# Pair scores in a ring of 42 members instead of 43, with six members scored through scaled weights

## The chip, the cores and the metric

The kernel runs on one core of a Trainium2 chip. The time is device time in microseconds (us) of one launch. Three runs of the kernel before gave a median of 784.16 us.

## The reference

For each of 512 groups of 48 members, every member has a vector of 256 numbers (a row of `person_embed`). Every one of the 1128 pairs of a group gets an elementwise product `e`, a hidden layer of 30 units, a gate, and a softmax over the pairs:

```python
v = person_embed[group]                       # 512 x 48 x 256
iu, ju = np.triu_indices(48, k=1)             # 1128 pairs
e = v[:, iu, :] * v[:, ju, :]
h = sigmoid(einsum('bpd,dh->bph', e, W1) + b1)
a = sigmoid(einsum('bph,ho->bpo', h, W2) + b2)[..., 0]
second = einsum('bpd,bp,d->b', e, softmax(a, axis=1), p)
return sigmoid(sum(first_embed[group]) + second) * 2 - 1
```

## The kernel before

The groups are worked in 128 quads of four groups. A row of 256 numbers is cut into two halves of 128 (`c`), which lie on the 128 partitions, so a quad has `U` = 8 units (2 halves x 4 groups), each of them a row of 48 members.

**One quad.** GpSimd (POOL) gathers table rows by indirect DMA into `gathered` (three tiles of 128 rows for two quads: `gather_even`, `gather_odd`). TensorE transposes them into PSUM (`members`, `transpose_quad`). ScalarE copies them to SBUF as `ringed` (`ring_quad`): 48 members and then a repeat of the first members of the ring, so that the ring can be read past its end.

**Two ways to score a pair.** The first `XH` = 5 members (the "heads") are scored against all later members without making products: their vectors scale the weights (`scaled`, 62 ScalarE instructions for each block of 8 quads, `scale_weights`, L672), and TensorE multiplies these scaled weights by the ring itself (`make_member_scores`, L545: 5 heads x 2 halves x 4 groups = 80 matmuls of 43 to 47 columns). The other `RN` = 43 members form a ring: their 903 pairs are 21 rows of 43 products, row k being the ring times itself turned by k. VectorE makes the first 11 rows and then 4 or 5 more (`products`, L453, reading `members` in PSUM and `ringed` in SBUF), POOL makes the 5 or 6 rows that are left (`multiply`, L331); the tables `ROWS_DVE` and `ROWS_DVE_LAST` give VectorE's share by quad. TensorE scores the products in two halves (`make_scores`, L533: 16 matmuls of 452 columns each).

**Heads.** Blocks of 8 quads hold 32 groups, so 5 x 32 = 160 head rows: POOL gathers them for each block in a tile of 128 rows and one of 32 (`gather_heads`, L321), TensorE transposes them in four pieces (L527) during four quads of a block, and ScalarE copies them to `heads` (L718). The indices come from `raw_heads`, loaded by SP's queue.

**Order on the engines.** TensorE, for quad q: score half 0 (needs VectorE's first 11 rows), gates of quad q-1 (needs ScalarE's `hidden`), then, when VectorE is through with quad q, the transposes of quad q+2; then, when POOL is through with quad q, score half 1, the member scores, and a transpose of heads. ScalarE: ring copies of quad q+2, tanh over the ring's scores of q (L712), tanh over the member scores (L714), copy of heads, gates' tanh in each fourth quad (L724), then 7 or 8 scalings for the next block (10 or 11 in block 0, whose own 62 scalings come before and in quads 0 and 1). VectorE and POOL start quad q when its ring copy is made and score half 1 of quad q-2 is done (`pairs` has two buffers). SP's queue writes sums and gates to HBM and reads them back at the end for the softmax.

## Time and profile before

| | |
|---|---|
| median of three runs | 784.16 us (782.77 to 785.37) |
| the profiled execution: its time, its span | 781.03 us, 779.3 us |
| TensorE (PE) | busy 741.8 us, 95% |
| VectorE (DVE) | busy 758.1 us, 97% |
| ScalarE (ACT) | busy 625.3 us, 80% |
| GpSimd (POOL) | busy 713.8 us, 92% |
| mean granted TensorE clock | 0.99 |
| first and last group of products of VectorE start | 11.9 and 764.0 us |

Busy shares say which engines are near their limit, not which one sets the pace: TensorE's matmuls overlap, and POOL's issuing of DMAs is only partly counted. Lines such as L453 are lines of the kernel's text.

### The profile page before, as it was taken

Reading aid. Unit: us, or ns where it says so; the run is one execution under the profiler, and the core shown is the slowest. Engines: PE = TensorE matmul, PEld = TensorE weight load, DVE = VectorE, ACT = ScalarE, POOL = GpSimd, SP = SyncE. Lnnn points to the kernel's source line nnn. Section 1 sums busy time; section 2 is a strip of 40 time slices with the busy share of each in tenths; the row PEclk is TensorE's granted clock in tenths of the full one; section 3 lists DMA queues with packets and bytes.
Section 4 is the critical chain, followed back from the end, with each engine's and each line's share of the span. In section 5 each row is a group of like instructions: output and inputs, shape, how many; then the busy total and the mean of one; then the engine's idle time right before and its main releaser. Section 6 shows DMA issues by size and latency. Waiting matters only on the chain.

```text
span 779.3 us, 39593 instructions
## 1 busy us (share of the span) xinstructions
PE 741.8 (95%) x17928; PEld 412.9 (53%) x17928; DVE 758.1 (97%) x316; ACT 625.3 (80%) x1675; POOL 713.8 (92%) x370
## 2 busy tenths in 40 slices
PE   4899999999999999999999999999999999999897
PEld 1455555555564555555555565555555555555454
DVE  6999999899999999989999999999989999999997
ACT  3999888788887878778887887878878887888544
POOL 6999999999999999999999999999999999999985
PEclk9999999999999999999999999999999999999999
DMA  4222222222232322322222232322322222222622
GB/s 49 49 46 45 48 45 50 45 43 45 50 54 36 57 45 39 50 50 44 46 49 44 46 57 37 48 48 41 53 45 49 46 47 46 45 51 39 177 77 60
DMA packets 25160, 39.75 MB, mean 51 GB/s; under 512 B 16348, under 2 KB 16592, under 8 KB 24992
## 3 DMA queue, kind: packets, MB, share of 16 engines
q0 software_dynamic: 10496, 28.02, 22.6%
q1 hardware_dynamic: 14136, 9.19, 4.3%
q8 instruction: 141, 2.31, 1.2%
q14 instruction: 27, 0.22, 0.1%
q10 hardware_dynamic: 360, 0.00, 0.0%
HBM read 32.64 MB, written 4.48 MB: 48 GB/s over the span
## 4 chain that ended last, share of the span: by engine, by line
POOL 48%; issue 42%; PE 3%; DMA 3%; ACT 2%; SPq 1%; DVE 0%; DVEq 0%; POOLq 0%; ACTq 0%
POOL pairs L331 23%; POOL gathered L306 22%; POOL heads_rows L321 4%; PE score L533 2%; DMA gathered<-in_table_dram,person_idx 1%; DMA scaled<-sum_rows 1%; SPq L289 1%; ACT scaled L672 1%; PE members L521 1%; DMA gathered<-in_table_dram,soon_idx 1%; PE by_member L545 1%; DMA raw_soon<-in_r_group_dram 0%; ACT hidden L712 0%; DMA gate_rows<-gates 0%; SPq L280 0%
## 5 line engine op out<-in xcount | busy, mean ns | idle before, releaser
L453 DVE TENSOR_TENSOR pairs<-members,ringed 128x3784 f32<-128x3784 f32 (+3 forms) x256 | 740.0, 2966 | 11.0 <-PE score L533 9.6
L331 POOL TENSOR_TENSOR pairs<-ringed 128x1720 f32<-128x1720 f32 (+1 forms) x128 | 488.4, 3815 | 5.7 <-ACT ringed L663 1.9
L533 PE MATMUL score<-pairs,weights 128*32 128x452 f32 x4096 | 454.1, 555 | 16.0 <-POOL pairs L331 14.2
L672 ACT ACTIVATE scaled<-heads,weights 128x160 f32<-128x160 f32 (+1 forms) x992 | 362.2, 558 | 0.0
L712 ACT ACTIVATE hidden<-score,bias 128x904 f32<-128x904 f32 x127 | 129.2, 1017 | 115.4 <-PE score L533 113.9
L306 POOL DMA_INDIRECT gathered<-in_table_dram,person_idx x186 | 180.7, 971 | 38.6 <-issue 38.6
L533 PEld LDWEIGHTS score<-pairs,weights 128*32 128x32 f32 x4096 | 121.8, 109 | 154.7 <-issue 121.8
L545 PEld LDWEIGHTS by_member<-ringed,scaled 128*32 128x32 f32 x10240 | 132.4, 111 | 69.1 <-issue 65.3
L545 PE MATMUL by_member<-ringed,scaled 128*32 128x47 f32 (+3 forms) x10240 | 133.9, 205 | 1.4 <-ACT scaled L672 1.2
L521 PE MATMUL members<-ident,gathered 128*128 128x128 f32 (+1 forms) x512 | 128.1, 302 | 6.4 <-DMA gathered<-in_table_dram,person_idx 3.6
L557 PEld LDWEIGHTS gates_of<-hidden,gate_w 128*32 128x32 f32 x2976 | 81.0, 109 | 54.1 <-issue 41.5
L521 PEld LDWEIGHTS members<-ident,gathered 128*128 128x128 f32 (+1 forms) x512 | 70.6, 138 | 66.8 <-issue 9.2
L557 PE MATMUL gates_of<-hidden,gate_w 128*32 128x94 f32 x2976 | 89.2, 244 | 0.0
L662 ACT COPY ringed<-members 128x384 f32<-128x384 f32 x128 | 67.2, 525 | 13.1 <-PE members L521 13.1
L714 ACT ACTIVATE hidden<-by_member,bias 128x225 f32<-128x225 f32 x127 | 56.7, 447 | 5.0 <-PE by_member L545 2.7
L321 POOL DMA_INDIRECT heads_rows<-in_table_dram,heads_idx x32 | 30.8, 964 | 9.8 <-issue 9.1
L663 ACT COPY ringed<-members 128x168 f32<-128x168 f32 x128 | 39.3, 307 | 0.0
L657 ACT COPY firsts_table<-gathered 128x6 f32<-128x6 f32 x64 | 14.9, 233 | 6.0 <-PE members L521 6.0
L527 PE MATMUL by_member<-ident,heads_rows 128*128 128x128 f32 x64 | 18.7, 296 | 0.7 <-DMA heads_rows<-in_table_dram,heads_idx 0.7
L724 ACT ACTIVATE gates<-gates_of,bias 128x376 f32<-128x376 f32 x31 | 18.0, 581 | 0.0
L718 ACT COPY heads<-by_member 128x128 f32<-128x128 f32 (+1 forms) x60 | 13.2, 221 | 0.0
L527 PEld LDWEIGHTS by_member<-ident,heads_rows 128*128 128x128 f32 x64 | 9.0, 140 | 5.0 <-DMA heads_rows<-in_table_dram,heads_idx 1.1
(85 smaller groups left out, 55.9 us busy)
## 6 DMA issues: line engine op xcount, KB each, us to landing
gate_rows<-gates SPq DMA_DIRECT2D x372, 5.9 KB
gathered<-in_table_dram,person_idx POOLq DMA_INDIRECT x186, 3.5
sum_rows<-hidden SPq DMA_DIRECT2D x124, 17.6 KB
scaled<-gate_rows SPq DMA_DIRECT2D x1, 1692.0 KB
scaled<-sum_rows SPq DMA_DIRECT2D x1, 1692.0 KB
heads_rows<-in_table_dram,heads_idx POOLq DMA_INDIRECT x32, 3.7
scaled<-gate_rows SPq DMA_DIRECT2D x1, 493.5 KB, 3.8
scaled<-sum_rows SPq DMA_DIRECT2D x1, 493.5 KB, 5.6
```

The source lines that it names most:

```text
L306: nc.gpsimd.indirect_dma_start(gathered[:, o % 2, j, :], None, table[:, :], bass.IndirectOffsetOnAxis(ap=idx, axis=0)).then_inc(done[o % 2 ...
L321: nc.gpsimd.indirect_dma_start(heads_rows[0:rows, block % 2, j, :], None, table[:, :], bass.IndirectOffsetOnAxis(ap=heads_idx[0:rows, j, b ...
L331: nc.gpsimd.tensor_tensor(rows_of(quad, k0, ROWS + 1 - k0), repeated(ringed[:, quad % STEP, :, XH:G], ROWS + 1 - k0), ring_from(quad, k0, ...
L453: nc.vector.tensor_tensor(rows_of(quad, k0, nk), repeated(here[:, :, XH:G], nk), ring_from(quad, k0, nk), ALU.mult).then_inc(done, 1)
L521: last = nc.tensor.transpose(members[:, quad % 2, c * QB * G + col:c * QB * G + col + p1 - p0], gathered[p0:p1, slot, j, c * P:(c + 1) * P ...
L533: last = nc.tensor.matmul(score[CT * t:CT * (t + 1), quad % 2, s, 0:BANK], weights[:, c, :], pairs[:, quad % 2, c, t, s * BANK:(s + 1) * B ...
L545: last = nc.tensor.matmul(by_member[CT * t:CT * (t + 1), col:col + G - 1 - a], scaled_w[:, block % 2, c, a * BG + QB * at + t, :], ringed[ ...
L557: nc.tensor.matmul(gates_of[CT * j:CT * (j + 1), at:at + QUARTER], gate_w[:, s, :], hidden[:, quad % 2, pair:pair + QUARTER], start=(s == ...
L662: nc.scalar.copy(ringed[:, quad % STEP, :, 0:G], here)
L672: last = nc.scalar.activation(to, by, ACT.Copy, scale=weights[:, c, h:h + 1])
L712: nc.scalar.activation(by_ring, score[:, slot, :, 0:BANK], ACT.Tanh, bias=bias1[:, :]).then_inc(s_read, 1)
L714: last = nc.scalar.activation(here[:, 0:MEMBER], by_member[:, 0:MEMBER], ACT.Tanh, bias=bias1[:, :])
```

## The change

Six heads are scored through scaled weights instead of five. The ring has 42 members, which is an even number: 861 pairs are 20 rows of 42 and half a row (21 products of members that lie opposite each other), which VectorE makes in an instruction of its own between its two others. The 192 head rows of a block are a tile of 128 (members 0 to 3) and 64 (members 4 and 5); the 64 of two blocks are gathered together in one indirect DMA of 128 rows. Their indices are loaded by four DMAs on ScalarE's queue, ahead of its other loads. A head's matmul now has 42 to 47 columns (96 of them for a quad), a score matmul 431 columns, and a scaling 192 elements for each partition.

```diff
-    XH = 5
+    XH = 6
     RN = G - XH
     ROWS = (RN - 1) // 2
-    RINGED = ROWS * RN
+    HALF = RN // 2
+    RINGED = ROWS * RN + HALF
     BANK = (RINGED + 1) // 2
...
+    REST = HEAD_ROWS - P
+    PACK = P // REST
...
-    ROWS_DVE = (16, 16, 16, 16, 15, 16, 15, 16)
-    ROWS_DVE_LAST = (15, 15, 15, 14)
+    ROWS_DVE = (15, 15, 15, 16, 15, 15, 15, 15)
+    ROWS_DVE_LAST = (15, 14, 14, 13)
...
                 def load_heads(k0, k1, done):
-                    for a in range(XH):
-                        j, row = divmod(a * BG, P)
-                        sp.dma_start(raw_heads[row:row + BG, j, k0:k1], by_block[a, :, k0:k1],
+
+                    for a in range(QB):
+                        sp.dma_start(raw_heads[a * BG:(a + 1) * BG, 0, k0:k1], by_block[a, :, k0:k1],
...
+                def gather_rest(n):
+
+                    nc.gpsimd.indirect_dma_start(
+                        heads_rows[:, n % 2, 1, :], None, table[:, :],
+                        bass.IndirectOffsetOnAxis(ap=heads_idx[:, 1, n:n + 1], axis=0)
+                    ).then_inc(s_gath_rest[n % 2], 16)
...
-                    if at in (2, 3) and block + 2 < BLOCKS:
-                        gather_heads(block + 2, at - 2)
+                    if at == 2 and block + 2 < BLOCKS:
+                        gather_heads(block + 2)
+                    if at == 3 and block + 2 < BLOCKS and (block + 2) % PACK == 0:
+                        gather_rest((block + 2) // PACK)
...
+                    nc.vector.tensor_tensor(rows_of(quad, 1, ROWS_FIRST), repeated(here[:, :, XH:G], ROWS_FIRST),
+                                            ring_from(quad, 1, ROWS_FIRST), ALU.mult).then_inc(s_first_rows, 1)
+                    half = pairs[:, quad % 2, :, :, ROWS * RN:RINGED].rearrange("p c b i -> p (c b) i")
+                    nc.vector.tensor_tensor(half, here[:, :, XH:XH + HALF],
+                                            ringed[:, quad % STEP, :, XH + HALF:G], ALU.mult)
+                    k0, nk = 1 + ROWS_FIRST, rows_dve(quad) - ROWS_FIRST
+                    nc.vector.tensor_tensor(rows_of(quad, k0, nk), repeated(here[:, :, XH:G], nk),
+                                            ring_from(quad, k0, nk), ALU.mult).then_inc(s_edve, 1)
...
+                for k in range(PACK):
+                    for a in range(QB, XH):
+                        row = k * REST + (a - QB) * BG
+                        nc.scalar.dma_start(raw_heads[row:row + BG, 1, 0:BLOCKS // PACK], by_pack[k, a, :, :],
+                                            allow_slow_non_contiguous=True).then_inc(s_raw_heads, 16)
```

## Rows read from the trace of the kernel before

**Rows 1.** The page's costliest group: busy, mean ns of one | idle before, releaser
```profile
L453 DVE TENSOR_TENSOR pairs<-members,ringed 128x3784 f32<-128x3784 f32 (+3 forms) x256 | 740.0, 2966 | 11.0 <-PE score L533 9.6
```
**Rows 2.** Groups by line and shape, whole span: busy us, mean ns | idle before
```profile
L453 DVE TENSOR_TENSOR pairs<-members,ringed 128x3784 f32<-128x3784 f32 x128 | 523.7, 4091 | 11.0 <-PE score L533 9.6 <-ACT ringed L663 1.0
...
L331 POOL TENSOR_TENSOR pairs<-ringed 128x1720 f32<-128x1720 f32 x94 | 339.4, 3611 | 3.5 <-ACT ringed L663 1.9
L453 DVE TENSOR_TENSOR pairs<-members,ringed 128x1720 f32<-128x1720 f32 x94 | 182.1, 1937 | 0.0
L306 POOL DMA_INDIRECT gathered<-in_table_dram,person_idx x186 | 180.7, 971 | 38.6 <-issue 38.6
L331 POOL TENSOR_TENSOR pairs<-ringed 128x2064 f32<-128x2064 f32 x33 | 143.9, 4359 | 1.0 <-PE score L533 0.4
...
L672 ACT ACTIVATE scaled<-heads,weights 128x160 f32<-128x160 f32 x930 | 343.7, 562 | 0.0
...
L453 DVE TENSOR_TENSOR pairs<-members,ringed 128x1376 f32<-128x1376 f32 x33 | 52.2, 1580 | 0.0
...
L321 POOL DMA_INDIRECT heads_rows<-in_table_dram,heads_idx x32 | 30.8, 964 | 9.8 <-issue 9.1 <-PE score L533 0.6
L672 ACT ACTIVATE scaled<-heads,weights 128x120 f32<-128x120 f32 x62 | 18.5, 505 | 0.0
```
**Rows 3.** Who waited for whom, whole span: us in total, times, longest us
```profile
ACT hidden L712 <- PE score L533: 113.9, 119, 4.0
...
PEld score L533 <- POOL pairs L331: 15.7, 11, 1.6
...
DVE pairs L453 <- PE score L533: 9.6, 14, 2.0
...
PEld gates_of L557 <- ACT hidden L714: 7.7, 21, 0.7
```
**Rows 4.** Timeline of POOL, two products eight quads apart: start us, us
```profile
183.89 4.39 POOL L331 TENSOR_TENSOR pairs<-ringed 128x2064 f32<-128x2064 f32 x1
...
231.07 4.32 POOL L331 TENSOR_TENSOR pairs<-ringed 128x2064 f32<-128x2064 f32 x1
```
**Rows 5.** Timeline of PE's matmuls, two quads: start us, us
```profile
205.80 1.73 PE L533 MATMUL score<-pairs,weights 128*32 128x452 f32 x16
207.34 0.99 PE L545 MATMUL by_member<-ringed,scaled 128*32 128x47 f32 x80
208.26 0.25 PE L527 MATMUL by_member<-ident,heads_rows 32*128 32x32 f32 x1
208.44 1.73 PE L533 MATMUL score<-pairs,weights 128*32 128x452 f32 x16
209.99 0.68 PE L557 MATMUL gates_of<-hidden,gate_w 128*32 128x94 f32 x24
210.59 0.99 PE L521 MATMUL members<-ident,gathered 128*128 128x128 f32 x4
211.52 1.73 PE L533 MATMUL score<-pairs,weights 128*32 128x452 f32 x16
...
216.95 1.72 PE L533 MATMUL score<-pairs,weights 128*32 128x452 f32 x16
```
**Rows 6.** Timeline of ACT, the ring copies of quads 2 and 10
```profile
24.14 0.55 ACT L662 COPY ringed<-members 128x384 f32<-128x384 f32 x1
...
71.87 0.57 ACT L662 COPY ringed<-members 128x384 f32<-128x384 f32 x1
```
**Rows 7.** Waits of ACT between 24 and 77 us, all of them
```profile
ACT hidden L712 <- PE score L533: 0.4, 2, 0.2
```
**Rows 8.** Timeline of the start, DVE
```profile
5.05 0.17 DVE L399 TENSOR_SCALAR heads_neg<-raw_heads 128x2 f32<-128x2 int32 x1 [1.41 <-DMA raw_heads<-in_r_group_dram]
```
**Rows 9.** The chain that ended last, its longest piece near the end
```profile
765.52 5.59 DMA scaled<-sum_rows
```
**Rows 10.** Groups by line and shape, a small copy of DVE
```profile
L471 DVE COPY firsts<-firsts_table 128x192 f32<-128x192 f32 x1 | 0.6, 628 | 0.0
```

More of the change, by code:

```diff
@@ L343, in _ @@
                 pool.wait_ge(s_heads_idx, 1)
[L344 to L345 removed]
+                gather_heads(0)
+                gather_rest(0)
                 gather_odd(0)
@@ L402, in person_rows, with head_indices @@
                                                           op0=ALU.mult, op1=ALU.add)
[L404 to L408 removed]
+                def head_indices(j, k0, k1):
+                    return person_rows(heads_idx[:, j, k0:k1], heads_in[:, j, k0:k1], heads_neg[:, j, k0:k1],
+                                       raw_heads[:, j, k0:k1])
                 nc.vector.memset(bias1[:, :], 0.0)
@@ L450, in products @@
                     here = members[:, quad % 2, 0:U * G].rearrange("p (u i) -> p u i", i=G)
-                    for k0, nk, done in ((1, ROWS_FIRST, s_first_rows),
-                                         (1 + ROWS_FIRST, rows_dve(quad) - ROWS_FIRST, s_edve)):
-                        nc.vector.tensor_tensor(rows_of(quad, k0, nk), repeated(here[:, :, XH:G], nk),
-                                                ring_from(quad, k0, nk), ALU.mult).then_inc(done, 1)
+                    nc.vector.tensor_tensor(rows_of(quad, 1, ROWS_FIRST), repeated(here[:, :, XH:G], ROWS_FIRST),
[6 more added lines that the diff above has]
+                                            ring_from(quad, k0, nk), ALU.mult).then_inc(s_edve, 1)
                 products(0)
-                dve.wait_ge(s_raw_later, 16 * XH)
-                head_indices(2, BLOCKS).then_inc(s_later_idx, 1)
+                dve.wait_ge(s_raw_later, 16 * QB)
+                head_indices(0, 2, BLOCKS).then_inc(s_later_idx, 1)
                 dve.wait_ge(s_heads_copied, CH)
@@ L526, in transpose_heads @@
                     rows = HEAD_TILES[j][1] - HEAD_TILES[j][0]
-                    return nc.tensor.transpose(by_member[:, col:col + rows], heads_rows[0:rows, block % 2, j, c * P:(c + 1) * P],
-                                               ident[0:rows, 0:rows])
+                    r0, slot = (REST * (block % PACK), block // PACK % 2) if j else (0, block % 2)
+                    return nc.tensor.transpose(by_member[:, col:col + rows],
+                                               heads_rows[r0:r0 + rows, slot, j, c * P:(c + 1) * P],
+                                               ident[r0:r0 + rows, r0:r0 + rows])
                 def make_scores(quad, s):
@@ L622, in _ @@
                         later, c, j = heads_with(quad)
-                        pe.wait_ge(s_gath_heads[later % 2], 32 * (later // 2 + 1))
+                        n = later // PACK
+                        pe.wait_ge(s_gath_heads[later % 2], 16 * (later // 2 + 1))
+                        pe.wait_ge(s_gath_rest[n % 2], 16 * (n // 2 + 1))
                         last = transpose_heads(later, c, j, MEMBER)
```

33 lines of the change are left out of this document (14 added, 19 removed).

## The prediction

> **What bounds the kernel now.** I read four views in this order: the groups by shape, the waits, the timeline of each engine in the steady middle, and the timeline of block 0. The page shows VectorE at 97%, TensorE at 95% and POOL at 92%; the reader is to see that this order is not the order of who sets the pace.
>
> The pace is 47.18 us for a block of 8 quads, read from two POOL products eight quads apart [rows 4]. Each engine's work for a block is then summed from its own rows:
>
> - POOL [rows 2]: 6 products of 5 rows (3.611 us) and 2 of 6 rows (4.359) are 30.4. Twelve gathers take 0.971 each and 38.6/186 = 0.21 of issue time, 14.2. Two gathers of heads take 0.964 + 9.8/32 = 1.27 each, 2.5. Sum 47.1 us: POOL is never idle and sets the pace.
> - VectorE [rows 2]: 8 x 4.091 + 6 x 1.937 + 2 x 1.580 = 47.5. These durations overlap: all 256 add up to 759.2 us but cover 740.0 [rows 1], so each costs 0.075 less than its mean. 47.5 - 16 x 0.075 = 46.3 us.
> - TensorE [rows 5]: a quad with a heads transpose of 32 rows takes 211.52 - 205.80 = 5.72, one without takes 216.95 - 211.52 = 5.43. I take 5.80 for one of 128 rows (an estimate: 0.08 over the 32-row one, whose own slot is 208.44 - 208.26 = 0.18). Four quads without, two and two with: 44.8 us when nothing makes it wait.
> - ScalarE waits 113.9/127 = 0.90 us in a quad for TensorE's scores [rows 3]: about 40 us of work in a block. Block 0 is the exception. There it waits only 0.4 us in 53 [rows 7], because it has all of its own block's and the next block's scalings to make.
>
> TensorE waited 15.7 us for POOL, and VectorE 9.6 us for TensorE [rows 3]: a late POOL makes a late score, which makes a late release of `pairs`. Four engines thus stand at 47.1, 46.3, 44.8 and about 40.
>
> **The change, part by part.**
>
> *POOL.* It keeps 7 products of 5 rows of 42 (1680 elements) and one of 4 (1344) in a block. At 3.611/1720 = 2.10 ns an element these are 3.53 and 2.82, together 27.5. Gathers of octets stay 14.2; gathers of heads go from 2 to 1.5, 1.9. Sum 43.6 us. POOL gives up 3.5 us a block and is no longer the bound, so its saving counts only down to the next engine. The packed gather moves 128 rows instead of 32 every second block; it is issued more than half a block before its transpose, whose cover is that distance.
>
> *VectorE.* One element costs (4.091 - 1.937)/2064 = 1.044 ns, and (1.937 - 1.580)/344 = 1.038 [rows 2]. Eleven rows of 42 (3696) take 3.999, four rows (1344) 1.547, five (1680) 1.895. The half row is 168 elements. No row of before shows a product this small; from the line through the others it has 0.145 + 168 x 1.04 ns = 0.320, less 0.075 of overlap, 0.245. The low bound is the elements alone, 0.175. The high bound is the small copy, 628 ns for 192 elements [rows 10], 0.549 for 168. I take 0.245, because the half row reads PSUM and SBUF like its neighbours in Rows 2. Over the whole run: 128 x 3.999, 16 x 1.895, 109 x 1.547, two of 3 rows (1.198), one of 2 (0.85) and 128 x 0.320 are 755.0; less 384 x 0.075 it covers 726.2 us. Against 740.0 that is **-13.8 us**. A block is 45.5 us.
>
> *TensorE.* Score halves shrink with their columns, 431/452 of 1.54 us (207.34 - 205.80), twice: -0.14 a quad. The member scores go from 80 to 96 matmuls; 80 take 208.26 - 207.34 = 0.92, so 11.5 ns each, and 16 more cost +0.18. Low bound: by columns alone, 267/225 of 0.92, which is +0.17. High bound: the pace of the gates' matmuls, 24 in 0.60 (210.59 - 209.99), 25 ns each, +0.40. I take the member matmuls' own pace, the nearest row. Two transposes of 64 instead of 32 rows add some 0.03 each. A block becomes 44.8 + 8 x 0.04 + 0.06 = 45.1 us, without waits. The waits for `hidden` (7.7 us in all, half a microsecond a block, [rows 3]) come on top: TensorE is at 45.6 and VectorE at 45.5. They are now level.
>
> Here a rule of the Trainium skill speaks against the change. First the row: a member matmul starts 11.5 ns after the one before it [rows 5]. The page "TensorE: Matmul & The Clock Gate", section "Back-to-back issue gap", gives an issue floor of about 25 ns for small matmuls, however few their columns. By that floor the 16 matmuls would cost 0.40 and not 0.18 us. The trace does not agree with it for these matmuls, which go to four column groups of the array, and the sum keeps the row.
>
> *ScalarE.* A scaling of 120 elements has a mean of 505 ns and one of 160 elements 562 [rows 2]: 1.42 ns an element. 192 elements cost 46 ns more, and the 144 of block 0's own 34 ns more. Low bound: nothing, if the mean is all latency. High bound: in proportion, a fifth of 562, 112 ns, which is 0.87 us a quad and more than the cover. I take the slope between the two rows, 46. In a block from 1 on that is 7.75 x 46 = 0.36 us a quad; of the 0.90 of waiting, 0.2 also goes with the shorter quad, so 0.34 is left as cover. Without that cover each further 0.1 us a quad would cost 12 us in all. In block 0 there is no cover. Ring copies of quads 2 and 10 start at 24.14 and 71.87 [rows 6]. Between the first scalings and the copy of quad 10 lie 62 own scalings (+2.1) and 62 of block 1 (+2.8): +4.9, less the 0.4 of waiting, plus some 0.2 for the longer heads transposes. The copy of quad 10 starts near 76.5 and is done at 77.4. VectorE, unhindered, starts quad 1 at about 21.1 (as before) and takes 3.999 + 1.547 + 0.320 - 0.225 = 5.64 a quad, so it wants quad 10 at 72.2. It is late by **+5.2 us**. This does not come back, since VectorE has no other slack.
>
> *Waits that remain.* The 9.6 us that VectorE waited came from POOL's pace, and go. But TensorE is level with VectorE, and ScalarE has little left. Bounds: 0, and 9.6 again. I take **5 us**, the middle, for the blocks after block 0: -4.6.
>
> *Start.* SP's queue issues four index loads instead of five, and ScalarE's queue four new ones ahead of its loads of W2 and b1. VectorE waited 1.41 us for the indices [rows 8]; two queues work on them now, so they come about as before. Queued behind the four issues on ScalarE are its loads and its first ring copy; that copy waits for the first gather and transposes anyway, which hides them. If that cover were gone, it would cost a microsecond or two, once. VectorE has 3 index instructions fewer (-0.4), a shorter first quad (-0.3), and two scalings of 1488 instead of 1240 elements (+0.5). Together **-0.2**.
>
> *End.* The last chain goes through SP's writes of gates and a read of 5.59 us [rows 9], and starts from quad 124. The last three quads get faster by 0.24 each, which this chain does not give back: **+0.7**.
>
> **The sum**: -13.8 - 0.2 + 5.2 - 4.6 + 0.7 = -12.7. The profiled execution took 781.0 us (span 779.3), so 768.3. The three runs have a median of 784.2, 3.1 above it; with the same difference I say **771.5 us**.
>
> **The rivals.**
>
> 1. *VectorE alone sets the pace* and ScalarE does not hold it in block 0, nor does TensorE later: the +5.2 and the 5 of waits go, 761 to 766 us. For it: means of overlapped ScalarE instructions exaggerate their slope. Against it: ScalarE has no idle time in block 0 at all.
> 2. *TensorE becomes the bound.* Its waits for `hidden` grow as ScalarE's cover shrinks, and a block settles near 46.1, not 45.7. Half a microsecond in 15 blocks gives 776 to 781.5. For it: 45.6 against 45.5 above.
> 3. *The further matmuls cost 25 ns each*, as the gates' do: TensorE is at 44.8 + 8 x 0.26 + 0.06 + 0.5 = 47.4 a block, over the 47.18 of today, +3; with block 0's loss (+4.9 at ScalarE) and the end it takes about 792, slower. It decides from +0.37 us a quad for the member scores upward, where a block reaches 47.18. That is also what the floor on the page "TensorE: Matmul & The Clock Gate" would give.
> 4. *The half row costs what the small copy costs*, 0.549: VectorE +39 us, and the 10 us of waits vanish in it: about 800. From 0.44 us for one upward nothing is gained.
> 5. *The relief does not reach the pace*: whatever replaces POOL as bound gives the same 47.2, within 782 to 786.
>
> **How the numbers follow.** Forecast (767 to 776) 0.62; rival 1 0.10; rival 2 0.14; rival 3 0.05; rival 4 0.03; rival 5 0.06. A change under 0.3% cannot be told from none here (the three runs spread by that much). Faster is the forecast with rivals 1 and 2, 0.86; same 0.06; slower 0.08. The range 764 to 780 leaves out rivals 3 to 5 and the ends of 1 and 2; the forecast's own range is 767 to 776.
>
> **What would show it.** The steady block should take 45.6 to 46.0 us. POOL should wait for ring copies or scores, some 1.5 to 2 us a block, and TensorE's waits for POOL should be gone. VectorE's 384 products should cover about 726 us, the half row with a mean of 0.32. The member scores should take 1.10 us instead of 0.92. In block 0 VectorE should wait about 5 us for `ringed`, in several pieces between 30 and 78 us, with ScalarE never idle there. A steady block over 46.3, a scaling mean over 0.65 us or a half row over 0.4 would make the prediction wrong on the slow side; no waits for `ringed` in block 0 on the fast side.

## The result: 0.4% faster, where 1.6% was forecast

The changed kernel takes 781.18 us (median of ten runs, 778.72 to 785.63) against 784.31 for the kernel before, measured with it (ten runs, 782.77 to 785.98). The ratio is 0.9962, with a 95% interval of 0.9944 to 0.9979: faster, by 3.1 us. The forecast was 771.5 us, a gain of 12.7, with a range from 764 to 780. The profiled execution took 778.72 us (span 777.0); that of before 781.03 (779.3).

The page of the changed kernel: the span, the busy times and the chain that ended last.

```profile
span 777.0 us, 43869 instructions
...
PE 748.9 (96%) x19976; PEld 428.5 (55%) x19976; DVE 747.8 (96%) x441; ACT 683.9 (88%) x1675; POOL 673.0 (87%) x362
...
PE 87%; ACT 8%; DMA 2%; issue 2%; SPq 1%; POOL 0%; DVE 0%; DVEq 0%; ACTq 0%
```

Read the last line first, beside that of the kernel before:

```profile
POOL 48%; issue 42%; PE 3%; DMA 3%; ACT 2%; SPq 1%; DVE 0%; DVEq 0%; POOLq 0%; ACTq 0%
```

The chain that ended last was POOL and its issuing; now it is TensorE for 87%. POOL went from 713.8 to 673.0 us of work and VectorE from 758.1 to 747.8, as the change is built to do. TensorE went the other way, from 741.8 to 748.9.

The groups by shape (busy us, mean ns | idle before), which answer to [rows 1, 2]:

```profile
L463 DVE TENSOR_TENSOR pairs<-members,ringed 128x3696 f32<-128x3696 f32 x128 | 512.3, 4002 | 17.6 <-ACT ringed L689 8.1 <-PE score L551 7.1
L698 ACT ACTIVATE scaled<-heads,weights 128x192 f32<-128x192 f32 x930 | 398.6, 623 | 0.0
L343 POOL TENSOR_TENSOR pairs<-ringed 128x1680 f32<-128x1680 f32 x109 | 394.2, 3617 | 40.4 <-PE score L551 30.1 <-ACT ringed L689 8.8
L312 POOL DMA_INDIRECT gathered<-in_table_dram,person_idx x186 | 180.5, 970 | 37.8 <-issue 30.9 <-PE score L551 0.8
L469 DVE TENSOR_TENSOR pairs<-members,ringed 128x1344 f32<-128x1344 f32 x109 | 168.6, 1546 | 0.0
...
L343 POOL TENSOR_TENSOR pairs<-ringed 128x1344 f32<-128x1344 f32 x16 | 46.0, 2875 | 1.1 <-PE score L551 0.7
...
L466 DVE TENSOR_TENSOR pairs<-members,ringed 128x168 f32<-128x168 f32 x128 | 41.2, 322 | 0.0
...
L698 ACT ACTIVATE scaled<-heads,weights 128x144 f32<-128x144 f32 x62 | 19.8, 527 | 0.0
```

The products' durations are close to the ones forecast; a scaling of 192 elements takes 623 ns where 608 were expected. The half row, which no row of before could price, has a mean of 322 ns (forecast 320).

Who waited for whom over the whole span (us in total, times, longest), which answers to [rows 3]:

```profile
POOL pairs L343 <- PE score L551: 36.1, 46, 2.9
...
ACT hidden L738 <- PE score L551: 27.7, 92, 1.8
ACT hidden L740 <- PE by_member L563: 13.8, 20, 1.5
ACT hidden L740 <- PE by_member L544: 10.1, 26, 0.6
...
DVE pairs L463 <- ACT ringed L689: 8.1, 14, 1.2
...
DVE pairs L463 <- PE score L551: 7.1, 17, 1.6
```

The 15.7 us in which TensorE waited for POOL are gone. Instead POOL waits for TensorE, 36.1 us. VectorE waits 7.1 us for it (9.6 before) and ScalarE 51.6 in three lines, less than the 113.9 of one line before, as its scalings have grown. The pace, read from two POOL products eight quads apart as in [rows 4]:

```profile
223.56 2.88 POOL L343 TENSOR_TENSOR pairs<-ringed 128x1344 f32<-128x1344 f32 x1
270.34 2.88 POOL L343 TENSOR_TENSOR pairs<-ringed 128x1344 f32<-128x1344 f32 x1
```

That is 46.78 us a block. I take the pace from here on as the mean of twelve blocks, from the third to the fourteenth (quads 16 to 111), between the starts of TensorE's second score halves: 47.09 before, 46.51 after. By the same marks (and VectorE's first product for the start) the 2.3 us between the two spans are -0.1 at the start, +3.8 in the first eight quads, +0.9 in the next, -7.0 in the twelve steady blocks (12 x 0.58), -0.3 in what is left, +0.4 at the end. The forecast had about -17 in the steady blocks. Ten us are missing there, and nearly all there.

**Where they went.** The timeline of TensorE, SP's queue and POOL in quads 0 and 1 of a block (start us, us), which answers to [rows 5]. The kernel before had 11.5 ns for each member matmul, 0.92 us for the burst of 80.

```profile
262.18 1.65 PE L551 MATMUL score<-pairs,weights 128*32 128x431 f32 x16
263.66 1.14 PE L563 MATMUL by_member<-ringed,scaled 128*32 128x47 f32 x96
264.63 1.65 PE L551 MATMUL score<-pairs,weights 128*32 128x431 f32 x16
266.08 0.69 PE L575 MATMUL gates_of<-hidden,gate_w 128*32 128x94 f32 x24
266.70 1.00 PE L537 MATMUL members<-ident,gathered 128*128 128x128 f32 x4
267.63 1.66 PE L551 MATMUL score<-pairs,weights 128*32 128x431 f32 x16
269.11 1.00 PE L563 MATMUL by_member<-ringed,scaled 128*32 128x47 f32 x41
270.46 1.13 PE L563 MATMUL by_member<-ringed,scaled 128*32 128x45 f32 x55 [0.36 <-issue]
271.43 1.65 PE L551 MATMUL score<-pairs,weights 128*32 128x431 f32 x16
```

```profile
265.89 6.57 SPq L295 DMA_DIRECT2D gate_rows<-gates  x12
```

```profile
268.08 0.98 POOL L312 DMA_INDIRECT gathered<-in_table_dram,person_idx  x1 [0.16 <-issue]
269.37 0.95 POOL L326 DMA_INDIRECT heads_rows<-in_table_dram,heads_idx  x1 [0.30 <-PE score L551]
270.34 2.88 POOL L343 TENSOR_TENSOR pairs<-ringed 128x1344 f32<-128x1344 f32 x1
```

In quad 0 the 96 member matmuls are through in 0.97 us (264.63 - 263.66). In quad 1 the same 96 take 2.32 us (271.43 - 269.11), and they wait for no semaphore. What is different is that SP is issuing its twelve writes of gates to HBM and POOL is issuing a gather. This repeats at fixed places: in each block quad 1 takes 1.2 to 2.3 us, quad 4 mostly 1.26 and quad 5 1.3; the others take 0.97, or 1.07 where a heads transpose follows (quad 2 now and then up to 1.37). Over 90 to 730 us this burst, from its first matmul to the next one of another kind, has a mean of 1.19 us with a heads transpose behind it and 1.18 without (before: 0.965 and 0.873).

### The profile page after: what moved, and what is told of

Read it like the earlier page. It is cut to its first block, busy times and chain, and to the rows that moved or that the text cites. A ratio compares the mean times of both kernels' runs of the same rounds, so it can differ in the third digit from the quotient of the medians.

```text
span 777.0 us, 43869 instructions
## 1 busy us (share of the span) xinstructions
PE 748.9 (96%) x19976; PEld 428.5 (55%) x19976; DVE 747.8 (96%) x441; ACT 683.9 (88%) x1675; POOL 673.0 (87%) x362
## 3 DMA queue, kind: packets, MB, share of 16 engines
q8 instruction: 157, 2.57, 1.4%
## 4 chain that ended last, share of the span: by engine, by line
PE 87%; ACT 8%; DMA 2%; issue 2%; SPq 1%; POOL 0%; DVE 0%; DVEq 0%; ACTq 0%
PE score L551 47%; PE by_member L563 17%; PE members L537 14%; PE gates_of L575 8%; ACT scaled L698 5%; PE by_member L544 2%; ACT hidden L738 1%; DMA scaled<-sum_rows 1%; SPq L295 1%; DMA heads_rows<-in_table_dram,heads_idx 1%; ACT hidden L740 0%; ACT ringed L688 0%; DMA raw_soon<-in_r_group_dram 0%; POOL gathered L312 0%; DMA gate_rows<-gates 0%
## 5 line engine op out<-in xcount | busy, mean ns | idle before, releaser
L463 DVE TENSOR_TENSOR pairs<-members,ringed 128x3696 f32<-128x3696 f32 x128 | 512.3, 4002 | 17.6 <-ACT ringed L689 8.1
L343 POOL TENSOR_TENSOR pairs<-ringed 128x1680 f32<-128x1680 f32 (+2 forms) x128 | 453.8, 3546 | 46.7 <-PE score L551 36.1
L551 PE MATMUL score<-pairs,weights 128*32 128x431 f32 x4096 | 428.8, 533 | 1.4 <-issue 1.2
L698 ACT ACTIVATE scaled<-heads,weights 128x192 f32<-128x192 f32 (+1 forms) x992 | 418.4, 617 | 0.0
L469 DVE TENSOR_TENSOR pairs<-members,ringed 128x1344 f32<-128x1344 f32 (+2 forms) x128 | 202.1, 1579 | 0.0
L563 PE MATMUL by_member<-ringed,scaled 128*32 128x47 f32 (+4 forms) x12288 | 164.8, 205 | 6.5 <-ACT scaled L698 3.1
L738 ACT ACTIVATE hidden<-score,bias 128x862 f32<-128x862 f32 x127 | 125.5, 988 | 32.6 <-PE score L551 27.7
L740 ACT ACTIVATE hidden<-by_member,bias 128x267 f32<-128x267 f32 x127 | 61.7, 486 | 27.6 <-PE by_member L563 13.8
L466 DVE TENSOR_TENSOR pairs<-members,ringed 128x168 f32<-128x168 f32 x128 | 41.2, 322 | 0.0
L689 ACT COPY ringed<-members 128x160 f32<-128x160 f32 x128 | 37.7, 295 | 0.0
```

The source lines that it names most:

```text
L343: nc.gpsimd.tensor_tensor(rows_of(quad, k0, ROWS + 1 - k0), repeated(ringed[:, quad % STEP, :, XH:G], ROWS + 1 - k0), ring_from(quad, k0, ...
L463: nc.vector.tensor_tensor(rows_of(quad, 1, ROWS_FIRST), repeated(here[:, :, XH:G], ROWS_FIRST), ring_from(quad, 1, ROWS_FIRST), ALU.mult). ...
L469: nc.vector.tensor_tensor(rows_of(quad, k0, nk), repeated(here[:, :, XH:G], nk), ring_from(quad, k0, nk), ALU.mult).then_inc(s_edve, 1)
L551: last = nc.tensor.matmul(score[CT * t:CT * (t + 1), quad % 2, s, 0:BANK], weights[:, c, :], pairs[:, quad % 2, c, t, s * BANK:(s + 1) * B ...
L563: last = nc.tensor.matmul(by_member[CT * t:CT * (t + 1), col:col + G - 1 - a], scaled_w[:, block % 2, c, a * BG + QB * at + t, :], ringed[ ...
L698: last = nc.scalar.activation(to, by, ACT.Copy, scale=weights[:, c, h:h + 1])
```

## The experiments

Each was timed beside the kernel before on one chip; its own time of before stands with it. "Block" is the mean of the twelve blocks named above.

**Which engine sets the pace.** Two kernels give TensorE less to do and change nothing else. The first makes the 80 matmuls of five members and leaves the sixth member's 42 pairs unscored.

```diff
-                    for a in range(XH):
+                    for a in range(XH - 1):
```

> The changed kernel, but TensorE leaves out the member scores of the sixth head: 80 matmuls a quad instead of 96, so those 42 pairs of each group are not scored. All else stays. Theory 1 (TensorE sets the pace of the changed kernel, with its 96 member matmuls): a block falls from about 46.5 us to VectorE's 45.5, the time by some 12 to 15 us, to about 767. Theory 2 (VectorE sets the pace and waits for ScalarE's late ring copies): TensorE's matmuls are cover, the time stays within 2 us of the changed kernel's 781.

Measured: 764.76 us against 783.51, ratio 0.9754 (0.9732 to 0.9776), block 45.54. The second makes only the first 8 of a quad's 24 gate matmuls, so that most gates are not computed:

```diff
-                    for s in range(SEGS):
+                    for s in range(1):
```

> The changed kernel, but only the first third of each quad's gates is made up to the last four quads: 8 gate matmuls a quad instead of 24. Theory 1 (TensorE sets the pace): 0.4 us less TensorE work a quad, more than the 16 member matmuls, so again a block at VectorE's 45.5 and about 766 us. Theory 2 (ScalarE and VectorE): no change beyond 2 us. If only the member scores matter for some reason of their own (their operands, not TensorE's time), this run stays near 781 while the one with five heads scored falls.

Measured: 764.08 us against 783.51, 0.9754 (0.9733 to 0.9776), block 45.20. Sixteen small matmuls a quad less, of members or of gates, give 16 to 17 us against the changed kernel. TensorE is the bound of the changed kernel. In the first of them VectorE is the next:

```profile
PE 732.3 (96%) x17928; PEld 409.0 (54%) x17928; DVE 744.3 (98%) x441; ACT 682.0 (89%) x1675; POOL 673.7 (88%) x362
```

Its block of 45.54 is VectorE's 45.5 of the forecast, and its time is in the range of rival 1. The second run's 45.20 shows that this sum stands some 0.3 us above what VectorE needs.

**Is POOL's relief real?** The kernel before, with one row fewer for POOL in each quad (those pairs are not multiplied):

```diff
-                    nc.gpsimd.tensor_tensor(rows_of(quad, k0, ROWS + 1 - k0),
+                    nc.gpsimd.tensor_tensor(rows_of(quad, k0, ROWS - k0),
```

> The kernel before (five heads, ring of 43), but POOL leaves out the last row of its products in every quad, so one row of 43 pairs is not made: POOL drops from 47.1 to 41.3 us a block, nothing else changes. It shows what the kernel before would have gained from a free POOL alone. By the sum of the prediction the next limit is VectorE at 46.3: about 773. If TensorE's slow member scores bind it first, as in the run with the packing alone, it ends at 777 or above; if POOL was never the bound, it stays at 784.

Measured: 768.81 us against 783.26, 0.9824 (0.9802 to 0.9846), block 46.07, VectorE at 98%. POOL did set the pace of the kernel before, and VectorE stood behind it at 46.1 (the forecast had 46.3). It came out faster than the 773 us expected of it. The other way round, the changed kernel with three rows more for POOL and three fewer for VectorE in a block:

```diff
-    ROWS_DVE = (15, 15, 15, 16, 15, 15, 15, 15)
+    ROWS_DVE = (15, 14, 15, 15, 15, 14, 15, 15)
```

> The changed kernel with 118 instead of 121 rows of a block made by VectorE, the other 3 by POOL: VectorE 44.4 us a block, POOL 45.7. Theory 1 (TensorE sets the pace at 46.5): nothing changes, within 2 us of the changed kernel. Theory 2 (VectorE sets the pace): a block shortens by up to 0.8 us, some 10 us in all, to about 771.

Measured: 794.17 us against 783.51, 1.0132 (1.0107 to 1.0158), block 47.57. Its busy line:

```profile
PE 762.4 (96%) x19976; PEld 434.1 (55%) x19976; DVE 736.1 (93%) x441; ACT 686.0 (87%) x1675; POOL 707.1 (89%) x362
```

Both theories missed. VectorE and POOL both have room, and TensorE is the one that became longer, with the same instructions: its member scores have a mean of 1.33 us.

**The packed gather alone.** Five members as before, and the heads beyond four gathered for four blocks at once:

```diff
-    XH = 6
+    XH = 5
...
-    ROWS_DVE = (15, 15, 15, 16, 15, 15, 15, 15)
+    ROWS_DVE = (16, 16, 16, 16, 15, 16, 15, 16)
...
```

> The packing alone: five heads and a ring of 43 as before, VectorE's and POOL's rows as before, but the 32 head rows beyond 128 are gathered for four blocks at once, and their indices come over ScalarE's queue. POOL drops from 47.1 to 46.1 us a block, VectorE stays at 46.3, TensorE at 44.8 plus hiccups. Theory 1 (three engines in a row of limits, the next one binds): a block at 46.4, the time 10 to 12 us under before, about 773, thus better than the whole change. Theory 2 (the kernel before was held by the handshake of the engines and not by POOL): within 3 us of before.

Measured: 779.21 us against 783.51, 0.9935 (0.9913 to 0.9957), block 46.82. Fewer gathers help by themselves, 4.3 us, less than the 10 to 12 of the first theory. Here too quad 1 of a block has slow member scores, mostly 1.8 us for 80. So the slow burst does not need the sixth member; it is there with a POOL that is less late.

**Block 0.** Sixteen of block 1's 62 scalings are left out in block 0, and their places are set to zero once by VectorE (so the heads' scores of block 1 lack 8 of the 30 hidden units).

```diff
+                nc.vector.memset(scaled_w[:, 1, :, :, 1:1 + HID:4], 0.0)
...
+                        if block == 1 and h % 4 == 1:
+                            continue
```

> The changed kernel, but ScalarE leaves out 16 of the 62 scalings for block 1 (they are made in block 0), so block 1's scores of the heads lack 8 hidden units; VectorE sets those weights to zero once at the start, which delays it by up to 2 us. Theory: VectorE's eight waits for ring copies in block 0 (5.0 us together) come from ScalarE being full there. Then most of them go, and with them 4 to 5 us less the delay at the start, so 2 to 4 us in all. Rival: in block 0 too TensorE is the one that is late, and nothing changes but the 2 us at the start.

Measured: 780.83 us against 783.26, 0.9957 (0.9938 to 0.9975): no gain over the changed kernel. The waits of VectorE between 15 and 90 us, of the changed kernel and then of this one:

```profile
DVE pairs L463 <- ACT ringed L689: 5.5, 9, 1.2
```

```profile
DVE pairs L464 <- PE score L552: 1.8, 2, 1.3
DVE pairs L464 <- ACT ringed L690: 1.5, 1, 1.5
```

The waits for `ringed` fall from 5.5 to 1.5 us, as they should if ScalarE's scalings cause them. But the memset takes 2.62 us ahead of the first products, which start at 16.84 us and not at 11.74. A VectorE that starts 5 us later finds its ring copies ready anyway. So this run shows neither the cause of the waits nor what they cost; for the cause there is the trace of the changed kernel, in which ScalarE waits for nothing between 24 and 78 us.

**What slows the member scores?** First theory: the length of the burst. Half of them were put ahead of each half of the matmuls of score half 1 (the first and the second 128 of the row), so that no burst of 96 is left:

```diff
...
+                            if t % 4 == 0:
+                                last = members_of(XH * 4)
+                            done = nc.tensor.matmul(score[CT * t:CT * (t + 1), quad % 2, 1, 0:BANK], weights[:, c, :],
...
```

> The changed kernel from quad 3 on with the same matmuls in another order: half of a quad's member matmuls ahead of each half of the second group of score matmuls, instead of all of them in one burst behind it. Theory A (a long burst of the smallest matmuls outruns what feeds TensorE with instructions, so that it takes 1.17 us in the mean where it can take 0.97 to 1.07): shorter bursts lose less, a block falls from 46.5 to about 45.5, the time to 766 to 772. Theory B (the slow bursts come from another engine's or queue's work at the same moment, or the time is TensorE's own): no gain, within 3 us of 781, or a little slower, as ScalarE gets the first ring scores later.

Measured: 853.56 us against 783.26, 1.091 (1.089 to 1.0931). Neither theory had expected so much. ScalarE now gets the ring's scores only after the member scores, and a new wait closes the circle:

```profile
ACT hidden L774 <- PE score L579: 142.7, 120, 4.0
...
PEld gates_of L604 <- ACT hidden L777: 59.9, 62, 1.4
PEld gates_of L604 <- ACT heads L781: 43.5, 58, 1.3
```

The kernel's order has score half 1 first for this reason. The time says nothing on the theory, but the trace does: from first to last start a half takes 0.56 us in the mean, 1.11 for the two, where the whole burst of the changed kernel takes 1.10. Bursts of 48 are slowed as well: 0.90 us while SP issues (26 of them), 0.67 while a gather's issue begins too (25), 0.48 with neither (123).

Second theory: SP's burst of twelve gate writes, behind each fourth quad. They are put off by one quad:

```diff
-                    if quad % STEP == 0 and quad > 0:
+                    if (quad % STEP == 0 and quad >= FETCH_EARLY) or (quad % STEP == 1 and STEP < quad < FETCH_EARLY):
```

> The changed kernel with SP's twelve writes of gates issued one quad later (at quads 1 and 5 of a block's eight instead of 0 and 4). In the changed kernel the member scores of quads 1 and 5 are slow in every block (1.3 to 2.3 and 1.35 us, against 0.97 and 1.07). Theory C (the writes of gates hold up TensorE's instructions): the slow places move on by one quad, to 2 and 6. If the slow places belong to places in TensorE's own program, they stay where they are. The time should stay within 3 us in both.

Measured: 782.64 us against 783.26, 0.9988 (0.9969 to 1.0006), block 46.71. The time is not better, but the slow places went along: from quad 1 to quad 2 (1.4 to 2.4 us) and from quad 5 to quad 6 (1.28). Quad 4 kept its 1.26. So the writes are a cause. Now spread, three writes behind each quad:

```diff
-                    if quad % STEP == 0 and quad > 0:
+                    burst = quad >= FETCH_EARLY
+                    if quad >= STEP and (quad % STEP == 0 or not burst):
...
-                        for qq in range(STEP):
+                        for qq in range(STEP) if burst else (quad % STEP,):
```

> The changed kernel with SP's twelve writes of gates for each four quads spread over these quads, three behind each, instead of twelve in a row behind every fourth. Delaying the twelve by a quad moved the slow member scores from quads 1 and 5 of a block to 2 and 6. If the burst of writes is what makes them slow (2.3 and 1.35 us instead of 0.97 and 1.07), they vanish: 0.4 to 1.3 and 0.28 us of a block, the time 8 to 15 us down, to 766 to 773. If each write costs TensorE the same wherever it is, the loss is only spread out and the time stays at 781.

Measured: **770.69 us** against 783.56, 0.9832 (0.9807 to 0.9858), block 45.92, member scores 1.15 and 1.08 us. That is 10 us less than the changed kernel with the same instructions and the same bytes. Quad 1 falls from a mean of 1.69 to 1.19 us and quad 5 from 1.33 to 1.12; quad 4 stays. The time is within a microsecond of the forecast, but that forecast was for the kernel without this spreading, so it does not bear it out. The control is the kernel before with the same spreading:

> Control: the kernel before with nothing but the writes of gates spread, three behind each quad. POOL sets its pace at 47.1 us a block, so TensorE's slow scores are hidden behind it whatever their cause: within 2 us of before. If it gets faster by more, POOL was not what held it.

Measured: 782.85 us against 783.56, 0.9993 (0.9979 to 1.0008), block 47.02. It gains nothing that could be told from the spread of the runs. And the packed gather alone with it:

> Five heads, ring of 43, the packed gathers of heads for four blocks, and the writes of gates spread, three behind each quad. Limits by sum: VectorE 46.3 us a block, POOL 46.1. If the burst of writes was what kept the packing alone at 46.8 us a block (member scores of quad 1 at 1.8 us), this one comes to 46.3, some 6 us under it, at 773. Otherwise it stays at 779.

Measured: 774.86 us against 783.56, 0.9885 (0.9859 to 0.991), block 46.55, where 46.3 was expected. So the sixth member and the half row are worth 4 us once the burst is gone (774.9 to 770.7).

**Is it the reading of `gates`, the packets or the issuing?** On the spread kernel, twelve copies from HBM to HBM (16 pieces of 376 bytes each) in a burst behind each fourth quad. They carry nothing that is used.

```diff
+                    if quad % STEP == 0 and 0 < quad < FETCH_EARLY:
+                        for n in range(STEP * SEGS):
+                            at_row = (quad // STEP * STEP * SEGS + n) * STEP_B
+                            sp.dma_start(spare[at_row:at_row + STEP_B, :], table[at_row:at_row + STEP_B, 0:QUARTER]
+                                         ).then_inc(s_spare, 16)
```

> The changed kernel with its writes of gates spread (770.7 us), and with twelve copies added in a row behind every fourth quad, as many and as large as the writes of gates were in the burst (16 pieces of 376 bytes each), but from the table in HBM to a spare place in HBM, with no access to SBUF. If any burst of small transfers from SP's queue delays TensorE, the member scores of quads 1 and 5 are slow again (1.3 to 2.3 and 1.35 us) and the time goes back to 779 to 785. If it is the reading of SBUF by the writes of gates, they stay fast and the time stays within 3 us of 771.

Measured: 786.03 us against 782.66, 1.0029 (1.001 to 1.0048), block 47.11. The added copies read no gate and don't touch SBUF, and the loss is back, 15 us and a little more than expected. The same trace parts the issuing from the transfers: 18 bursts of member matmuls ran while packets of SP's queue were still moving but neither SP nor POOL was issuing, and they took 0.94 us from first to last start, as in quiet. Then the burst of twelve with one piece each, and the same 192 pieces in one DMA:

```diff
-                            sp.dma_start(spare[at_row:at_row + STEP_B, :], table[at_row:at_row + STEP_B, 0:QUARTER]
+                            sp.dma_start(spare[at_row:at_row + 1, :], table[at_row:at_row + 1, 0:QUARTER]
```

> As the kernel with the gate writes spread (770.7 us), with twelve copies from HBM to HBM issued by SP's queue in a burst behind each fourth quad, but each copy only one piece of 376 bytes and not sixteen. The issues are those of the burst of whole copies (786.0 us), the packets a sixteenth. If SP's issuing of many DMAs is what slows the member scores, the time stays at 783 to 787 us and the member scores of quad 1 or 2 of a block take 1.4 to 2.3 us. If it is the small packets, it is 770 to 773 us and they take 1.0 to 1.3 us.

```diff
-                        for n in range(STEP * SEGS):
-                            at_row = (quad // STEP * STEP * SEGS + n) * STEP_B
-                            sp.dma_start(spare[at_row:at_row + STEP_B, :], table[at_row:at_row + STEP_B, 0:QUARTER]
+                        at_row = (quad // STEP - 1) * STEP * SEGS * STEP_B
+                        sp.dma_start(spare[at_row:at_row + STEP * SEGS * STEP_B, :],
+                                     table[at_row:at_row + STEP * SEGS * STEP_B, 0:QUARTER]).then_inc(s_spare, 16)
```

> As the kernel with the gate writes spread (770.7 us), with the same bytes copied from HBM to HBM as in the burst of twelve copies, in the same 192 pieces of 376 bytes, but as one DMA behind each fourth quad. If SP's issuing of many DMAs is what slows the member scores, the time is 770 to 773 us and no member score of quads 1 and 2 exceeds 1.3 us. If it is the small packets, it is 780 to 787 us.

Measured against 784.49 us: the tiny pieces 790.89 (1.0083, 1.0052 to 1.0115; block 47.43), the one DMA **770.53** (0.9827, 0.9795 to 0.9858; block 45.82). Both also wait for their copies once, in block 15, which the block times do not see. The tiny pieces cost 4 us more than the upper end of what was expected, and more than the whole copies; why isn't shown. With the one DMA three bursts of quads 1 and 2 exceed the 1.3 us named (1.32 to 1.40). The case against the bytes is in two lines of the page, the packets of the run with one DMA and then of the run with tiny ones:

```profile
DMA packets 31625, 42.64 MB, mean 55 GB/s; under 512 B 22796, under 2 KB 23040, under 8 KB 31440
```

```profile
DMA packets 26988, 40.70 MB, mean 52 GB/s; under 512 B 18156, under 2 KB 18400, under 8 KB 26800
```

The kernel with 4,600 more small packets is the fast one. What costs is the number of DMAs issued together: 348 from SP's queue instead of 29, about 0.6 us each. TensorE, SP's queue and POOL in quad 1 of a block with tiny pieces:

```profile
272.08 0.82 PE L574 MATMUL by_member<-ringed,scaled 128*32 128x47 f32 x43
273.24 1.01 PE L574 MATMUL by_member<-ringed,scaled 128*32 128x45 f32 x53 [0.33 <-issue]
274.17 1.25 PE L562 MATMUL score<-pairs,weights 128*32 128x431 f32 x9
```

```profile
268.88 6.09 SPq L294 DMA_DIRECT2D spare<-in_table_dram  x10
```

```profile
271.02 0.98 POOL L323 DMA_INDIRECT gathered<-in_table_dram,person_idx  x1 [0.16 <-issue]
272.31 0.94 POOL L337 DMA_INDIRECT heads_rows<-in_table_dram,heads_idx  x1 [0.31 <-issue]
```

**What is left with POOL.** The spread kernel, with 120 and with 118 rows a block for VectorE in place of 121 (the 118 divided as in the run with three rows more for POOL):

```diff
-    ROWS_DVE = (15, 15, 15, 16, 15, 15, 15, 15)
+    ROWS_DVE = (15, 15, 15, 15, 15, 15, 15, 15)
```

> The changed kernel with spread writes of gates and 120 instead of 121 rows of a block made by VectorE, 15 in each quad: VectorE 45.1 us a block, POOL 44.3. With spread writes a block takes 45.9, of which VectorE's waits are small, so VectorE and TensorE are both near it. If VectorE is the nearer, a block loses up to 0.35 us, 5 us in all: 766. If TensorE is, nothing changes (770), or it gets worse as in the run with 118 rows.

> The changed kernel with spread writes of gates and 118 instead of 121 rows of a block made by VectorE (44.4 us; POOL 45.7). With the burst this division took 794.2 us, 13 above the change. If that loss was the burst's meeting with TensorE at another moment, it goes: a block at 45.7, the time at 768 to 771. If POOL's longer products themselves delay TensorE's scores, the loss stays: 780 or more.

Measured against 782.66 us: 775.99 (0.9906, 0.9885 to 0.9926; block 46.20) and 787.37 (1.0062, 1.0045 to 1.0079; block 47.12). Each row moved to POOL costs 5 to 6 us, though in the second POOL is busy for 90% only. TensorE's member scores have a mean of 1.26 us there. The issues of gathers have moved into them: a gather's issue begins during a burst (or at most 0.05 us ahead of it) in 30 of 111 bursts of the spread kernel, in 42 of 112 with 120 rows and in 75 of 109 with 118. In the spread kernel those 30 take 1.22 us from first to last start; the 80 in which none begins, though in 52 of them one is already under way, take 0.96.

Last, the same 121 rows in another order, with the gate writes in a burst and spread:

```diff
-    ROWS_DVE = (15, 15, 15, 16, 15, 15, 15, 15)
+    ROWS_DVE = (14, 16, 15, 16, 14, 16, 14, 16)
```

> The same division of rows (14, 16, 15, 16, 14, 16, 14, 16) with the writes of gates in a burst as in the changed kernel. Same cause: the worst case, gather and writes at once with the member scores, needs the gather too, so taking the gathers out of the bursts gives back part of the 12 us: 771 to 776. Otherwise 781.

> The changed kernel with spread writes of gates and the same 121 rows of a block for VectorE, but dealt out so that POOL has 4 rows in the quads behind which it issues two gathers, and 6 or 5 in those with one: 14, 16, 15, 16, 14, 16, 14, 16. In the traces so far a burst of member matmuls takes some 0.94 us from first to last start while POOL multiplies, 1.08 while it issues a gather, and 1.6 to 1.7 while SP issues writes as well. With equal rows POOL's two gathers run into the burst (3.6 + 2.5 us are more than a quad of 5.75). If that meeting is the cause, it gets rarer, a block falls from 45.9 to 45.5 and the time from 770.7 to 765 to 768. If it is only a coincidence, the time stays at 771, or gets worse by VectorE's uneven quads.

Measured against 783.55 us: 777.5 (0.9926, 0.9908 to 0.9945; block 46.43) and **769.33** (0.9822, 0.9805 to 0.9838; block 45.63). POOL gets more rows where it issues fewer gathers. Against the same kernels with the rows in the old order that is 3 to 4 us with the burst, at the edge of what the two intervals tell apart, and about 1 with the writes spread, which they do not tell from none. Both stayed above what was expected (771 to 776, and 765 to 768). The second has the lowest ratio of the kernels that leave nothing out, 14.2 us (1.8%) under the kernel before it on its chip.

**Where all the differences lie.** From the traces, us a block: the mean member burst times eight, the block, and what is left of it.

```
                                  member bursts    block    the rest
changed                               9.5          46.5       37.0
118 rows                             10.7          47.6       36.9
order of rows                         9.3          46.4       37.1
writes spread                         8.9          45.9       37.0
spread, twelve whole copies          10.1          47.1       37.0
spread, twelve tiny copies           10.4          47.4       37.0
spread, one copy                      8.9          45.8       36.9
spread, 120 rows                      9.3          46.2       36.9
spread, 118 rows                     10.1          47.1       37.0
spread, order of rows                 8.7          45.6       36.9
```

In ten kernels the rest is the same within 0.2 us, and the block follows the bursts.

## Why the forecast was wrong, step by step

**The order before.** Right: POOL set the pace before, VectorE stood next, each within 0.3 us of the block that the runs with less work show (46.07 and 45.54 us against 46.3 and 45.5).

**POOL.** Right. Products of 3617 and 2875 ns were forecast at 3.53 and 2.82 us; its waits for ring copies and scores are 45 us, three a block where 1.5 to 2 were expected, as the block stayed longer.

**VectorE.** Its products last 755.6 us in sum (forecast 755.0), with 322 ns for the half row. They cover 729.6 us where 726.2 was forecast; the products overlap less, and 31 of them start after a wait. Outside block 0 VectorE waits some 12 us, and the forecast had 5.

**ScalarE in block 0.** Right in its sum, in part by luck. The 62 own scalings of 144 elements cost 22 ns more each and not 34 (527 against 505). The 62 of 192 elements that are made in block 0 for block 1 cover 26.5 us there, 3.9 more than 62 such scalings before, where 2.8 were expected. Together that is +5.3 where +4.9 was forecast. VectorE's waits for `ringed` up to 80 us (eight in all, of 0.26 to 1.15 us; two of them):

```profile
33.38 4.01 DVE L463 TENSOR_TENSOR pairs<-members,ringed 128x3696 f32<-128x3696 f32 x1 [0.95 <-ACT ringed L689]
...
59.42 4.01 DVE L463 TENSOR_TENSOR pairs<-members,ringed 128x3696 f32<-128x3696 f32 x1 [1.15 <-ACT ringed L689]
```

They are 5.0 us together; the forecast had 5.2, "in several pieces between 30 and 78 us". The first products start at 11.74 us (11.85 before), -0.1 where -0.2 was forecast.

**The end.** The longest piece near the end is 6.07 us (5.59 in [rows 9]), and from the start of the last second score half to the end it is 0.4 us longer; +0.7 was forecast.

**TensorE: the step that failed.** It said that 16 more member matmuls cost +0.18 us a quad, at "the member matmuls' own pace, the nearest row", and that TensorE would be at 45.1 us a block without waits and at 45.6 with them, level with VectorE. Undisturbed, the pace was right: 1.07 us for 96 with a heads transpose behind them and 0.97 without, +0.15. With it a block has 8.2 us of member bursts, and with the 37.0 us of the rest that is 45.2. But the mean grew by 0.22 and 0.31: a block has 9.5 us of them. These 1.3 us are what parts 46.5 from 45.2, and the waits for `hidden` that the forecast had in their place shrank. So the term for the member matmuls was mis-sized, and the reason is that it priced a burst by itself: the rows of before have that price only while POOL mostly multiplies beside the burst. The table has, from the traces, what a burst took from its first to its last start, in us, by what ran at the time, and the number of bursts in parentheses. POOL counts as issuing where it did so for over 0.45 us of the burst:

```
                          POOL issuing gathers,   POOL issuing   SP issuing   neither
                          SP issuing too          only           only
before (80 matmuls)              -                1.02 (9)       0.85 (27)    0.80 (73)
changed (96)                  1.73 (11)           1.06 (38)      1.21 (16)    0.94 (45)
with writes spread (96)          -                1.08 (68)              0.96 (42)
burst of tiny copies (96)     1.67 (31)           1.04 (26)      1.14 (23)    0.94 (28)
```

The columns are not fixed prices (SP's issuing alone goes with 0.85 us in one row and 1.21 in another): for POOL it matters whether an issue begins in the burst, as the runs with 120 and 118 rows show.

In the kernel before, TensorE followed POOL closely: the burst of a quad began 1.6 to 5.1 us behind the end of POOL's product for it, and in 87 of the 96 steady quads POOL was then multiplying the next one. In the changed kernel it begins 5.8 to 8.3 us behind. POOL has then made its next product too; in 48 of the 96 it is issuing a gather, and in the others it is doing nothing. TensorE became the last, and its bursts came to lie on the gathers' issues, and in quads 1 and 5 on the writes of gates as well.

**The rivals.** Rival 2 gives the place and the time (TensorE the bound, 776 to 781.5), at 0.14, though with a block of 46.1 and not 46.5. Its reason was another: waits for `hidden` that grow. They did not; the gates waited 3.1 us for it against 7.7 before. Rival 1 is what is left when TensorE has less to do, 764.8. Rival 4 is out (322 ns). Rival 3 is out: the further matmuls cost +0.22 and +0.31 us a quad and not +0.40. The page "TensorE: Matmul & The Clock Gate" of the Trainium skill, section "Back-to-back issue gap", gives an issue floor of about 25 ns for such small matmuls. The trace does not agree: 96 in 1.07 us are 11.1 ns each, and only the slowest bursts, 2.32 us, come to 24.

**Not settled.** Why the issuing of DMAs by SP and POOL slows TensorE's smallest matmuls isn't shown. The profile puts the gaps down to "issue". The score matmuls are not slowed: in the changed kernel the 16 of a half take 1.13 us from first to last start whether a gather's issue begins beside them (55 halves without SP) or none does (27). The fetching of instructions would be a candidate, but the bursts with packets of the profile's larger instruction queue (q8, 2.57 MB) in them are not the slow ones: of the 13 bursts of the changed kernel that met issues of both POOL and SP, however briefly, the 9 without such packets have a mean of 1.82 us and the 4 with them 1.27.

That the bytes in flight matter little is shown by the run with one DMA. Beside this stands what the Trainium skill says on its page "SBUF — State Buffer", section "SBUF: two separate sides": engine ports and DMA ports are disjoint, and neither a DMA nor a compute operation can slow the other. For the movement of data the trace agrees: of the 26 bursts of the changed kernel beside which nothing at all was issued, 25 had packets of POOL's gathers moving, and they took 0.94 us; the slowdown here goes with the issuing.

## What to carry to other kernels

Where a stage of many tiny matmuls sits behind the engine that you are about to relieve, its price in the trace of before is the price beside what that engine does then. Look what it will run beside afterwards, and give the engine that is to take over the pace a margin of more than its "own pace". Count DMAs issued in a burst, not only their bytes. Twelve issues last 6.6 us here, longer than a quad (5.8), and so must meet a burst of matmuls. Three last 1.6 us, and in the spread kernel they lie beside the matmuls of the gates; they meet the member burst in 1 of 111 quads. So the spreading costs nothing because of where the writes fall. When a relieved kernel gains less than its bound says, look for instructions of one kind that last longer at fixed places.

## What the runs showed of the hardware

From first to last start, a burst of 96 matmuls of 42 to 47 columns takes 0.94 us when nothing is issued beside it, 1.13 to 1.29 in the mean when POOL's issue of a gather begins in it, and 1.7 to 2.2 when SP issues DMAs too. SP's queue issues a small DMA every 0.54 us (a write of gates of 16 pieces), 0.59 (a copy of one piece of 376 bytes in HBM) or 0.63 (one of 16 pieces), and one DMA of 192 such pieces in 0.56. A scaling whose result is written with gaps lasts 505, 527, 562 and 623 ns in the mean for 120, 144, 160 and 192 elements.
